# A graph network's edge passes: TensorE picks more of the gathered columns, in f32 and ahead of time

### Which lines change?

1. **f32 instead of three bf16 parts.** The split (L858, L861, L1022, L1026) goes. One-hots are f32 and TensorE multiplies them by the table itself (`g.proj` in GAT, the node stage's `out` elsewhere): 28 f32 matmuls a GAT chunk instead of 84 bf16 ones.
2. **Keys by DMA.** `prepare` writes the keys, turned once by TensorE, to memory (`d_key`). SP loads each chunk's keys, broadcast to all partitions, into `keys`; TensorE's turn of keys per chunk (L929) and VectorE's `key_f` go. VectorE compares `keys` (SBUF) with the sets' first rows (now a copy in PSUM).
3. **Ahead.** In GAT the one-hots have two buffers and picks run AHEAD = 2 steps ahead: steps 1 to 3 all fill columns of chunk 0 (12 of its 28), which then gathers 16.
4. **Dot and first multi-head pass.** X = 2 there: two columns of every chunk are picked and 26 gathered, with sets of 4 table columns (13 sets, the last of one column), 512 columns a matmul. The table has to be kept in SBUF through the pass, so tiles are laid out anew: `b_rows` lies in the unused part of the kept table's rows, `prod`, `keys` and `found` share space.
5. **Spreads.** In dot and in multi without update, the next chunk's spreads (L1056) come after the logits instead of between the four parts of L1120.
6. **Node stages.** ScalarE does the next group's functions after copying a group's turned rows and before copying its result.

```diff
-COLS = {"gat": 4}
+COLS = {"gat": 4, "dot": 2, "multi": 2}
+SET_OF = {"gat": 7, "dot": 4, "multi": 4}
+AHEAD_OF = {"gat": 2, "dot": 0, "multi": 0}
+HOT_BUFS = {"gat": 2, "dot": 1, "multi": 1}
+PICKS = {SET_OF[kind]: (COLS[kind], AHEAD_OF[kind] + CHUNKS) for kind in COLS}
...
+        for n in range(1, AHEAD + 4 if X else 1):
+            if n > 2:
+                sp.wait_ge(s["hot_made"], X * (n - 2))
+            sp.dma_start(keys[:, n % 2], step_keys(n)).then_inc(s["keys_loaded"][n % 2], 16)
...
+            if X and more:
+                sp.sem_inc(s["sp_steps"], 1)
+                sp.wait_ge(s["hot_made"], X * (chunk + AHEAD + 2))
+                sp.dma_start(keys[:, b], step_keys(chunk + AHEAD + 4)).then_inc(s["keys_loaded"][b], 16)
...
-            gather(0, 0, K)
+            gather(0, 0, KG - X * AHEAD)
             gather(0, 1, KG)
...
+        sets = [0, SETS - 1, *range(1, SETS - 1)]
+
+        def columns(n, place, first=False):
+
             for i in range(X):
...
+                if not first:
+                    pe.wait_ge(s["cols_taken"], X * (n - 2) + i + 1)
+                pe.wait_ge(s["hot_made"], X * (n - 1) + i + 1)
+                for j in sets:
+                    c0, c1 = j * SET, min(j * SET + SET, C)
+                    mm = nc.tensor.matmul(ps_cols[i][:, 0:(c1 - c0) * TW], hot[:, place % HOTS, i, j, :],
+                                          table_sb[:, c0:c1, 0:TW], start=j == 0, stop=j == sets[-1])
                 mm.then_inc(s["cols_done"], 1)
...
+            if X and (more or b == 0):
+                columns(chunk + 2, b)
...
+        def one_hots(n, key, loads):
+
+            v.wait_ge(s["keys_loaded"][key], 16 * loads)
+            for i in range(X):
+                nc.vector.tensor_tensor(hot[:, n % HOTS, i], mid(keys[:, key, i, :], SETS), bc(ps_first, P),
+                                        ALU.is_equal).then_inc(s["hot_made"], 1)
+
+        def pick(n, out, link):
+
+            link(nc.vector.tensor_tensor(member[:], mid(g.iota[:, 0:SET], X), bc(in_set[:, n - 1, :], SET), ALU.is_equal))
+            for i in range(X):
+                v.wait_ge(s["cols_done"], X * (n - 1) + i + 1)
+                nc.vector.tensor_tensor(found[:, i], ps_cols[i].rearrange("p (c w) -> p c w", w=TW),
+                                        bc(member[:, i], TW), ALU.mult).then_inc(s["cols_taken"], 1)
+            v.wait_ge(s["cols_taken"], X * n)
+            link(nc.vector.tensor_reduce(out, found.rearrange("p x c w -> p x w c"), AX.X, ALU.add))
...
+            for n in range(1, HOTS + 1):
+                one_hots(n, n % 2, 1)
+            link = Link(v, s["first_link"])
+            for n in range(AHEAD):
+                pick(n + 1, rows[:, 0, KG - X * (AHEAD - n):K - X * (AHEAD - n), :], link)
+                one_hots(n + 3, (n + 3) % 2, (n + 4) // 2)
...
-            if kind != "gat":
-                if not update:
-                    spread_next(PARTS - 1)
+            if kind != "gat" and not update:
+                for i in range(PARTS):
+                    spread_next(i)
...
+                pick(chunk + AHEAD + 2, rows[:, 1 - b, KG:K, :], link)
             if X and more:
-                one_hots(chunk + 2)
+                n = b + AHEAD + 2 + HOTS
+                one_hots(n, n % 2, t + (n + 1) // 2)
...
+        before_projection(0)
+        for j in range(NG):
             if out_w:
                 copy_turned("project", j)
-                for k, (k0, k1) in enumerate(pieces):
...
+            if j + 1 < NG:
+                before_projection(j + 1)
+            for k, (k0, k1) in enumerate(pieces if out_w else ()):
+                act.wait_ge(s["multiplied"], NB * j + k + 1)
```

More of the change, by code:

```diff
@@ L208, in start @@
         later["b_rows"] = ph.sbuf("b_rows", [P, 2, K, D])[:]
+        g.key = ph.sbuf("key", [P, KT])
+        g.before, g.after = ph.sbuf("before", [P, P]), ph.sbuf("after", [P, P])
         banks = ph.psum("banks", [P, 8, 512])[:]
@@ L652, in edge_tiles @@
     EW = DE if kind == "multi" else 1
-    tiles = dict(b_rows=[P, K, BW], b_f=[P, 2, BW, K], values=[P, 2, R, K], state=[P, 2, K, R],
-                 prod=[P, K, D if kind != "gat" else 1], e_rows=[P, 2, K, EW],
-                 e_T=[P, K // 4 if kind == "multi" else 1, P], pre=[P, K, EW], sq=[P, K, EW],
-                 zeros=[P, K if clear is not None else 1, 96])
+    R2 = [P, 2, R, K], [P, 2, K, R]
+    b_f, prod, e_T = [P, 2, BW, K], [P, K, D if kind != "gat" else 1], [P, K // 4 if kind == "multi" else 1, P]
+    tiles = dict(values=R2[0], b_f=b_f) if kind == "dot" else dict(values=R2[0], prod=prod, e_T=e_T)
+    if X and kind != "gat":
+        kept = node_tiles("gat", out_w=3 * D)[1]
+        table = kept.pop("out")
+        tiles.update(before_table=[P, words(kept) - words(tiles)], kept_table=table)
+    else:
+        tiles.update(b_rows=[P, K, BW])
+    tiles.update({"b_f": b_f} if kind != "dot" else {"e_T": e_T})
+    tiles.update(state=R2[1], e_rows=[P, 2, K, EW],
+                 pre=[P, K, EW if update else 1], sq=[P, K, EW if update else 1],
+                 zeros=[P, K, 96] if clear is not None else [P, 1, 1])
     if X:
-        tiles.update(hot=[P, X, SETS, P // 2], split=[P, 3, C, TW // 2], found=[P, X, SET, TW])
+        tiles.update(hot=[P, HOT_BUFS[kind], X, SETS, P], found=[P, X, SET, TW if kind == "gat" else 1])
+        if kind != "dot":
+            tiles["keys"] = [P, 2, X, P]
     return dict(rows=[P, 2, K, TW]), tiles
@@ L716, in edges @@
                    "states_half tails_wide tails_turned join_link tails_shifted tails_exp tails_joined tails_given "
-                   "split_hi split_rest split_mid split_done keys keys_turned hot_made cols_done cols_taken",
-                   "idx_ready e_loaded gathered rows_used stored e_ready e_stored", "edge_")
+                   "hot_made cols_done cols_taken first_copied first_link",
+                   "idx_ready e_loaded gathered rows_used stored e_ready e_stored keys_loaded", "edge_")
     rows = rows["rows"]
-    b_rows, b_f, values, state, prod, e_rows, e_T, pre, sq, zeros = (
-        tiles[n] for n in "b_rows b_f values state prod e_rows e_T pre sq zeros".split())
+    b_f, values, state, e_rows, e_T, pre, sq, zeros = (
+        tiles[n] for n in "b_f values state e_rows e_T pre sq zeros".split())
+    free = flat(g.proj[:]) if kind == "dot" else None
+    prod = tiles["prod"] if kind != "dot" else free[:, 0:K * D].rearrange("p (k f) -> p k f", f=D)
+    b_rows = tiles["b_rows"] if "b_rows" in tiles else tiles["kept_table"][:, 0:K, TW:TW + BW]
     idx = ph.sbuf("idx", [P, 2, K], I32)
@@ L1079, in one @@
             v.wait_ge(s["spread_done"], (PARTS + 1) * (chunk + 1))
[L1080 to L1082 removed]
+            v.wait_ge(s["gathered"][b], 16 * (KG * (t + 1) - (X * AHEAD if b == 0 else 0)))
             nc.vector.tensor_copy(idx[:, b], g.src[:, bass.ds((chunk + 2) * K, K)]).then_inc(s["idx_ready"][b], 1)
[L1085 to L1086 removed]
             if update:
@@ L1602, in build @@
         g.d_edge = dram("d_edge", [EP, DE])
+        g.d_key = {n: dram(f"d_key{n}", [(steps + 1) * k * P]) for n, (k, steps) in PICKS.items()}
         start(nc, g, a)
```

250 lines of the change are left out of this document (117 added, 133 removed).

### What did one profiled run look like?

How to read it: one execution, slowest core, us unless ns; L and a number is a source line. 1 busy time by engine, 2 the same in 40 slices (tenths; PEclk the granted TensorE clock), 3 DMA queues, 4 the chain that set the end, 5 groups by cost and what they waited for, 6 DMA issues and landing times. The chain is left out here.

```text
span 11579.5 us, 81044 instructions
## 1 busy us (share of the span) xinstructions
PE 4527.7 (39%) x21281; PEld 2994.3 (26%) x21281; DVE 6948.0 (60%) x10441; ACT 2993.5 (26%) x3631; POOL 8617.9 (74%) x8304
## 2 busy tenths in 40 slices
PE   5434335663664565466366510002111322242222
PEld 5434323332332232233233210001111322232222
DVE  6333335664664566466466645554555599859997
ACT  1011012112112121211212122222223255534553
POOL 7888877776776777777677677776777677767775
PEclk7555557885886787688688755555555555555555
DMA  5333332221221222122133333333333344434443
GB/s 180 36 33 36 33 61 49 60 57 41 57 60 46 53 60 56 42 57 60 43 103 108 93 90 115 115 113 91 115 114 116 105 154 152 148 112 144 154 152 91
DMA packets 569608, 1015.35 MB, mean 88 GB/s; under 512 B 305748, under 2 KB 370232, under 8 KB 558280
## 3 DMA queue, kind: packets, MB, share of 16 engines
q0 software_dynamic: 378304, 398.64, 19.2%
q1 hardware_dynamic: 139398, 305.47, 7.8%
q10 hardware_dynamic: 51842, 310.55, 6.8%
HBM read 596.88 MB, written 430.03 MB: 89 GB/s over the span
## 5 line engine op out<-in xcount | busy, mean ns | idle before, releaser
L819 POOL DMA_INDIRECT turned<-d_t,idx x6516 | 6352.1, 975 | 1985.3 <-issue 1985.3
L937 PE MATMUL banks<-wide 128*128 128x462 bf16 x11340 | 2525.2, 389 | 1519.3 <-DVE wide L1062 1519.3
L937 PEld LDWEIGHTS banks<-wide 128*128 128x128 bf16 x11340 | 1167.2, 104 | 2843.0 <-DVE wide L1062 1397.7
L1084 DVE COPY idx<-src 128x28 int32 x252 | 45.8, 182 | 2486.8 <-DMA turned<-d_t,idx 2428.9
L627 POOL DMA_INDIRECT d_acc<-work,idx x784 | 1240.8, 1583 | 250.9 <-issue 233.8
L968 PE MATMUL banks<-ident,wide 128*128 128x128 f32 x994 | 283.9, 434 | 2557.9 <-ACT wide L839 1268.9
L894 ACT ACTIVATE banks<-factors 128x28 f32<-128x28 f32 (+1 forms) x252 | 55.7, 221 | 3947.2 <-DVE factors L1142 3947.2
L1169 DVE TENSOR_TENSOR_SCAN wide<-banks,wide 128x224 f32<-128x224 f32 (+1 forms) x1008 | 1023.7, 1076 | 5.8
L1153 DVE TENSOR_TENSOR wide<-turned,banks 128x1792 f32<-128x1792 f32 x252 | 871.5, 3458 | 0.0
L968 PEld LDWEIGHTS banks<-ident,wide 128*128 128x128 f32 x994 | 188.3, 230 | 2631.1 <-ACT wide L839 1325.7
L908 ACT COPY wide<-wide 128x924 f32<-128x924 f32 (+1 forms) x252 | 471.0, 1869 | 927.0 <-DVE wide L1169 927.0
(11 more groups left out here) (295 smaller groups left out, 8246.6 us busy)
## 6 DMA issues: line engine op xcount, KB each, us to landing
d_e<-wide ACTq DMA_DIRECT2D x168, 924.0 KB
turned<-d_t,idx POOLq DMA_INDIRECT x6516
d_e<-wide ACTq DMA_DIRECT2D x84, 1008.0 KB
wide<-d_b SPq DMA_DIRECT2D x60, 1344.0 KB
wide<-d_b SPq DMA_DIRECT2D x60, 896.0 KB, 4.7
wide<-d_edge SPq DMA_DIRECT2D x86, 448.0 KB, 7.2
d_b<-wide SPq DMA_DIRECT2D x28, 1344.0 KB, 5.0
d_b<-zeros ACTq DMA_DIRECT2D x1, 25088.0 KB, 75.8
```

The source lines that it names most:

```text
L819: gp.indirect_dma_start(rows[:, b, k, :], None, table[:, :], offset(idx[:, b, k:k + 1])).then_inc(s["gathered"][b], 16)
L937: mm = nc.tensor.matmul(ps_col[:, i, :], hot[:, i, j, :], flat(split[:, part, j * SET:(j + 1) * SET, :]), start=j == 0 and part == 0, stop ...
```

### How fast was the old version?

| | |
|---|---|
| median of 3 runs | 11566.93 us (11561.01 to 11568.49) |
| the profiled execution | 11581.25 us |
| its span, first to last instruction | 11579.5 us |
| mean granted TensorE clock | 0.630 of full |
| busy: POOL, VectorE, TensorE, ScalarE | 8617.9, 6948.0, 4527.7, 2993.5 us |
| gathers L819 | 6516, 975 ns each, 1985.3 us idle before them in all |

### What was expected?

GpSimd's issuing of gathers was taken to bound the kernel. Gains of 66 + 4 + 13 + 75 + 78 = 236 us, taken from 11566.9 us, gave 11331 us, range 11280 to 11430.

### Did it help?

The kernel now needs 1.9% less time.

The changed kernel takes 11338.1 us in the median of 8 runs (11321.2 to 11349.4), the kernel before 11561.9 us in 8 runs beside it: ratio 0.9807, 95% interval 0.9796 to 0.9817. On a later occasion the same pair gave 11342.2 and 11584.9 us, ratio 0.9794 (0.9780 to 0.9807). The forecast was 11331 us. The sum held; two of its terms were off, the first GAT pass and what held gathers cost in dot and multi.

What follows compares the result with a forecast made beforehand.

Steps and rivals of the forecast that it cites:

- Column cost: TensorE's f32 matmuls: 0.80 us per 462 columns at full clock; GAT step 25 us, dot and multi picks 24.2 us.
- GAT passes 2 to 5: Start of four GAT passes: chunk 0 issues 12 fewer gathers, 15.0 us, plus 1.5 us from the removed split; 66 us together.
- the lock of the split's subtractions: Start of GAT passes: the split's two-SBUF subtractions stretch four scatters from 0.96 to 1.33 us; removing them gains 1.5 us.
- only just in time: Start of a GAT pass: TensorE's three steps free chunk 0's rows at 2825, POOL ends its 40 gathers at 2827.
- First GAT pass: First GAT pass and its node stage: stalls on TensorE and gains 4 us, not 15; bounds -8 and +25.
- the picks start from there: First GAT pass: picks start at the last copy, near 1753.6, so chunk 2's gathers start at 1838 instead of 1842.6.
- Node stage ahead of dot: Node stage before the dot pass: exponent and root ahead of result copies remove POOL's idle before the last two groups, 13 us.
- Dot 75, multi 78: Dot and first multi-head pass: 26 gathers a chunk plus 1.2 us of holds, 33.7 us a chunk; gains 75 and 78 us.
- A: Start of all five GAT passes bound by TensorE, the 66 us go to nearly 0: 11391 us, chance 0.11.
- B: Dot and multi bound by TensorE's chain at 36 to 37 us a chunk: 11441 us, chance 0.10.
- C: TensorE's clock does not rise in f32 bursts, a GAT step takes 44.8 us: near 14,300 us, slower, chance 0.05.
- D: One-hots, their wide input moved from PSUM to SBUF, hold GpSimd's gathers: +350 us, 11681 us, slower, chance 0.04.

Runs made afterwards that it cites:

- the old order: Changed kernel with ScalarE again copying a group's result before the next group's functions, in all node stages: 11411.2 us, ratio 0.9841.
- the added matmuls: Changed kernel with each picked column's first matmul issued five times in dot and multi, 8 more matmuls a chunk: 11380.8 us, ratio 0.9837.
- the seven products: Changed kernel with the four products in dot and all multi-head passes made seven, with parts of the reduction between them: 11264.3 us, ratio 0.9734.

### Why was the prediction right, and where it was not?

**What bounds it: right.** POOL's gathers set every stage. Without picks, with other orders and with TensorE loaded, each pass moved by what its gathers cost.

**Column cost: right.** 24.1 us for a GAT step where 25 stood, 23 to 24.3 for the dot burst where 24.2 stood, with the first 3 to 4 us of a burst at 0.50 and the rest at 1.00. In the first pass, where TensorE runs without a break, a step is 4 x 5.43 = 21.7 us, 0.78 us a matmul of 462 columns against 0.80.

**GAT passes 2 to 5: right.** 16.5 us each was forecast; 15.7 to 18.2 measured over the two executions. The 15.0 at chunk 0 is there to the digit (64.99 us from first gather to chunk 2 before, 50.01 after), and the 49 scatters ahead of the second pass are busy 47.4 us instead of 49.1, so the lock of the split's subtractions was worth 1.7 for 1.5. The step "only just in time" was tight as said: the old order loses some 5 us a pass. The last copy came at 2718.6 where 2727 was put (5.4 us of that is this execution's start of the pass); the ring of a group did run at POOL's pace.

**First GAT pass: +4 was nearly nothing.** 961.3 to 960.2 and 962.1. Chunk 2's gathers began at 1837.82 where 1838 was forecast, but that agreement is luck: this execution was 4.3 us ahead of the one before when the pass began. The last copy came earlier than thought (1747.8, not 1753.6), and the first step did not start there: the one-hots waited 5.95 us for the key load, and TensorE began at 1755.19. The step that failed is "the picks start from there"; the load of the keys, which SP issued at 1749.97, behind the node stage's last store of the table, was not on the list of what a first step needs. The stall was 27.7 us where 23 was forecast. The experiment shows what the prediction could have seen and did not draw: at a pass bound by TensorE, two steps ahead are worse than one, by 22 us.

**Node stage ahead of dot: right**, 12.0 us for 13.

**Dot 75, multi 78: the mechanism right, one term mis-sized.** The gathers saved are 56 x 1.249 = 70 us in each. The rest of both terms, 5 and 8 us, was that products back to back cost only 1.2 us of holds a chunk, 34 us a pass. The runs with this layout have 31 to 53 in dot (46 in the mean, 1.6 a chunk) and 35 to 44 in multi (39, 1.4). Before it was 40 and 41, in one execution. So grouping gained nothing that shows, and the passes gained some 65 and 72 instead of 75 and 78. The assumption that failed is that a hold always ends with the running instruction: back to back it can last through all four. In the first execution the dot pass happened to have 31, and so showed 78.6 us for the pass beside 12 for the node stage, which looked like a forecast met.

**Update passes 0: right in the mean.** They showed -9 and -5 us in one execution, +1 and +4 in the other, from the same holds (excess 54 and 63 us against 61); edit 6 has no part in it, as the old order gives the same. Spreads of this kind are part of why the profiled executions differ by 259 us in one pair and the medians by 224.

**Rivals.** A was real and near: one edit (6) stood between it and the forecast. B: not so; the margin to TensorE's ring is about 5.5 us a chunk, found with the added matmuls. C: the clock rose. D: the mechanism exists and would have cost 300 us, had the first rows stayed in SBUF. The sum stood because the 20 us or so that the first pass, dot and multi missed are small beside its range of 150 us and hardly more than the 19 us by which the two pairs of medians differ (224 and 243), and of the other terms only the update passes were off by more than 2 us a stage. That dot and multi came near is partly luck of that kind.

### What carries over to other kernels?

Where GpSimd issues indirect DMAs without a break, look for gathers that take longer than the common duration and for what VectorE runs beside them: here every one stood beside an operation with both inputs in SBUF. Move one input to PSUM, or cut the operation up and put others between; and check that the pieces do not repeat in step with the gathers, as the seven products did. Work that another engine takes over at the start of a pass should be no more than that engine can finish by the time the first one is ready: count its steps for each pass, since the first pass may start from another place. And when a forecast and one profiled execution agree, compare a second one before each term is called right.

### What did the runs show of the hardware?

- A gather (indirect DMA issued by GpSimd) takes 0.944 us and follows the last by 1.249 us, whatever VectorE does with one SBUF input, or none. Beside a tensor_tensor with two SBUF inputs it took up to 1.8 us, and beside four of them back to back mostly up to 3.6, in one case 4.4. Moving one input of the one-hots from PSUM to SBUF made the excess 39 us in a GAT pass that had none, and 94 us in dot and multi, from 31 to 53; moving one input of the product from SBUF to PSUM (and making it dense) made it 0.
- A held gather ended 0.82 us after the instruction that held it: the group of four that began at 6985.72 ended at 6989.38, the gather at 6990.20.
- The product of 448 elements took 0.975 us in the median (four back to back 3.66) with both inputs in SBUF and 0.602 (four 2.21) with one in PSUM; the second operand was strided there and dense here, so which of the two made it shorter is open. The one-hots took the same from either place.
- TensorE at full clock streams 462 columns of f32 in 0.78 us, two records of the trace; a burst of such matmuls, behind 6 us of idle, had its first 4 us at 0.50 (1.2 GHz) and the rest at 1.00 (2.4 GHz).
